# A spectral convolution: ScalarE's loop of the inverse stage covers a quarter of an image in place of a whole one

**Profile.** The page is one execution under the profiler, slowest core; times in us unless marked ns, Lnnn a source line. Parts: engine busy times, 40 slices in busy tenths (PEclk is TensorE's granted clock), DMA queues, the critical chain, the costliest instruction groups (busy, mean ns, idle before and its releaser), DMA issues.

```text
span 2446.7 us, 112768 instructions
## 1 busy us (share of the span) xinstructions
PE 2077.4 (85%) x47589; PEld 1531.1 (63%) x47589; DVE 1474.3 (60%) x2311; ACT 1438.4 (59%) x2501; POOL 566.8 (23%) x525
## 2 busy tenths in 40 slices
PE   5676767676766679999999999999999999999978
PEld 1232423232455368878778778787787787888866
DVE  0000000000177868888888878787888887888844
ACT  2232333232488657767767667676676776777733
POOL 0000000000100733333333333333333333333300
PEclk8888889898988589999999999999999999999999
DMA  9999999999843159999989899898898988999978
GB/s 395 419 420 421 421 420 421 420 421 421 274 98 65 70 191 344 361 336 360 333 327 361 328 341 347 324 364 324 326 362 327 361 327 323 365 361 363 361 275 335
DMA packets 163741, 820.47 MB, mean 335 GB/s; under 512 B 64786, under 2 KB 65292, under 8 KB 65292
## 3 DMA queue, kind: packets, MB, share of 16 engines
q1 hardware_dynamic: 163164, 818.76, 89.0%
q0 software_dynamic: 432, 0.21, 0.1%
HBM read 550.69 MB, written 268.44 MB: 335 GB/s over the span
## 4 chain that ended last, share of the span: by engine, by line
PE 70%; DMA 15%; issue 6%; ACT 5%; DVE 3%; SPq 1%; ACTq 0%; DVEq 0%; POOL 0%; POOLq 0%
PE bank L524 21%; PE bank L562 21%; DMA ring<-in_x 15%; PE bank L552 9%; PE bank L533 9%; PE bank L387 5%; PE bank L420 2%; PE bank L403 2%; DVE brest L889 1%; ACT ring L230 1%; DVE ring L894 1%; ACT xt L721 1%; SPq L250 1%; PE bank L372 1%; ACT ring L644 1%
## 5 line engine op out<-in xcount | busy, mean ns | idle before, releaser
L343 POOL COPY copies<-spec 124x504 bf16 (+1 forms) x512 | 554.9, 1113 | 1109.6 <-PE bank L533 956.8
L721 ACT COPY xt<-bank 128x512 f32<-128x512 f32 x1024 | 552.9, 589 | 395.2 <-PE bank L524 346.0
L904 DVE TENSOR_TENSOR ring<-bank,ring 128x512 f32<-128x512 f32 x1024 | 636.1, 684 | 77.7 <-PE bank L562 77.6
L524 PE MATMUL bank<-ident,ring 128*128 128x128 f32 x4096 | 578.5, 285 | 57.9 <-ACT xt L721 37.1
L562 PEld LDWEIGHTS bank<-w_two,xt 64*64 64x64 f32 x32768 | 507.8, 136 | 107.6 <-issue 107.6
L524 PEld LDWEIGHTS bank<-ident,ring 128*128 128x128 f32 x4096 | 446.2, 143 | 171.5 <-ACT xt L721 109.8
L562 PE MATMUL bank<-w_two,xt 64*64 64x64 f32 x32768 | 544.1, 221 | 9.2 <-issue 9.0
L889 DVE SCALAR_TENSOR_TENSOR brest<-b,part,bank 126x512 f32<-126x512 bf16 x512 | 362.4, 745 | 235.9 <-ACT b L726 231.4
L387 PE MATMUL bank<-ring,dft_h 128*32 128x512 f32 x2048 | 302.8, 727 | 193.9 <-DMA ring<-in_x 160.1
L199 DVE COPY spec<-bank 128x336 f32<-128x336 f32 x64 | 47.7, 745 | 605.3 <-PE bank L403 599.9
L731 ACT CAST b<-brest 126x512 bf16<-126x512 f32 x512 | 317.9, 621 | 86.1 <-DVE brest L889 77.0
(11 more groups left out here) (46 smaller groups left out, 641.9 us busy)
## 6 DMA issues: line engine op xcount, KB each, us to landing
ring<-in_x SPq DMA_DIRECT2D x512, 1024.0 KB, 8.6
out_y<-ring SPq DMA_DIRECT2D x256, 1024.0 KB, 4.8
ring<-in_k_re SPq DMA_DIRECT2D x20, 320.0 KB, 3.6
ring<-in_k_im SPq DMA_DIRECT2D x20, 320.0 KB, 4.7
dft_w<-in_t_w SPq DMA_DIRECT2D x1, 160.0 KB
inv_w<-in_t_iw POOLq DMA_DIRECT2D x1, 124.0 KB, 9.0
ident<-in_t_id SPq DMA_DIRECT2D x1, 64.0 KB
inv_h<-in_t_ih POOLq DMA_DIRECT2D x1, 63.0 KB, 11.3
```

Source lines behind the costliest of these rows:

```text
L343: pool.tensor_copy(dst, src).then_inc(copies_in, 1)
L524: last = pe.transpose(bank[half][:, P * q:P * (q + 1)], ring[:, at:at + P], ident[:])
L721: act.copy(xt[:, d % 2, half * UNIT:(half + 1) * UNIT], bank[half][:]).then_inc(xt_in, 1)
L904: dve.tensor_tensor(x_unit, sub(bank[2 + u % 4][:], 0, [[1, UW], [UW, C]]), x_unit, ALU.add).then_inc(added, 1)
```

**Old kernel.**

- median of 3 runs: 2451.24 us (2450.58 to 2455.81)
- the profiled execution: 2448.48 us, its span 2446.7 us
- TensorE matmul busy: 2077.4 us (85%)
- VectorE busy: 1474.3 us (60%)
- ScalarE busy: 1438.4 us (59%)
- mean granted TensorE clock: 0.927
- bytes moved by DMA: 820.47 MB, mean 335 GB/s
- transfers on the two instruction queues: 38 (0.62 MB) and 107 (0.88 MB)

**Reference program.**

```python
fft = jnp.fft.rfftn(points, axes=(1, 2))
idx1 = jnp.concatenate([jnp.arange(H - M1 // 2, H), jnp.arange(0, M1 // 2)])
modes = fft[:, idx1, :M2, :]
modes = jnp.einsum('xyij,bxyj->bxyi', kernel, modes)
...
spec = spec.at[:, idx1, :M2, :].set(modes)
ifft = jnp.fft.irfftn(spec, s=(H, W), axes=(1, 2))
return ifft + points @ w_lin.T + points
```

**Change tried.** Each quarter of an image has four passes of `t`. ScalarE's program of the inverse stage is written for a quarter `Q`, as TensorE's is, and its loop runs over quarters 1 to 58 in place of images 1 to 12. The last quarters stand behind it, the final four in a loop of their own. The copies, their order and the values waited for are the same. TensorE's side only gets a name for its number of quarters.

```diff
+QUARTERS = TILES // 4
...
-            END = 4 * NB
+            END = QUARTERS * NB
...
-            def take_x(b, d, half):
-                g = b * STEPS + d
-                act.wait_ge(xt_done, 2 * g + half + 1)
-                wait(act, unit_done, g - 1)
-                act.copy(xt[:, d % 2, half * UNIT:(half + 1) * UNIT], bank[half][:]).then_inc(xt_in, 1)
+            def take_x(Q, s, half):
+                act.wait_ge(xt_done, 2 * (8 * Q + s) + half + 1)
+                wait(act, unit_done, 8 * Q + s - 1)
+                act.copy(xt[:, s % 2, half * UNIT:(half + 1) * UNIT], bank[half][:]).then_inc(xt_in, 1)
...
-            def inverse(b):
-                for t in range(TILES):
+            def quarter(Q, with_groups=4):
+                for t in range(4):
                     for i in range(4):
-                        take_x(b, 2 * t + i // 2, i % 2)
-                    for part_of in (first_part, second_part):
-                        for m in range(2):
-                            group(part_of, b, 2 * t + m + AHEAD)
+                        take_x(Q, 2 * t + i // 2, i % 2)
+                    if t < with_groups:
+                        for part_of in (first_part, second_part):
+                            for m in range(2):
+                                part_of(8 * Q + 2 * t + m + AHEAD, m)
...
-            inverse(0)
-            with act.Fori(1, NB - 3) as b:
-                inverse(b)
-            for b in range(NB - 3, NB):
-                inverse(b)
+            END = QUARTERS * NB
+            quarter(0)
+            with act.Fori(1, END - 5) as Q:
+                quarter(Q)
+            quarter(END - 5, with_groups=3)
+            with act.Fori(END - 4, END) as Q:
+                quarter(Q, with_groups=0)
```

More of the change, by code:

```diff
@@ L715, in _, with first_part @@
                 take_spread(10, i)
-            def take_x(b, d, half):
-                g = b * STEPS + d
-                act.wait_ge(xt_done, 2 * g + half + 1)
-                wait(act, unit_done, g - 1)
-                act.copy(xt[:, d % 2, half * UNIT:(half + 1) * UNIT], bank[half][:]).then_inc(xt_in, 1)
-            def first_part(b, n, v):
+            def take_x(Q, s, half):
+                act.wait_ge(xt_done, 2 * (8 * Q + s) + half + 1)
+                wait(act, unit_done, 8 * Q + s - 1)
+                act.copy(xt[:, s % 2, half * UNIT:(half + 1) * UNIT], bank[half][:]).then_inc(xt_in, 1)
+            def first_part(n, v):
                 act.wait_ge(iw_done, n + 1)
@@ L726, in first_part, with second_part @@
                 act.copy(b1[:, v % 2, :], bank[6 + v % 2][0:BROWS, :]).then_inc(b1_in, 1)
-            def second_part(b, n, v):
+            def second_part(n, v):
                 act.wait_ge(brest_in, n + 1)
@@ L731, in second_part @@
                 act.copy(b2[:, v % 2, :], brest[:, v % 2, :]).then_inc(b2_in, 1)
-            def inverse(b):
-                for t in range(TILES):
+            def quarter(Q, with_groups=4):
+                for t in range(4):
                     for i in range(4):
-                        take_x(b, 2 * t + i // 2, i % 2)
-                    for part_of in (first_part, second_part):
-                        for m in range(2):
-                            group(part_of, b, 2 * t + m + AHEAD)
[L741 to L745, removed]
-            inverse(0)
-            with act.Fori(1, NB - 3) as b:
-                inverse(b)
-            for b in range(NB - 3, NB):
-                inverse(b)
+                        take_x(Q, 2 * t + i // 2, i % 2)
[3 more added lines that the diff above has]
+                                part_of(8 * Q + 2 * t + m + AHEAD, m)
+            first_part(0, 0)
+            for n in range(AHEAD):
+                if n + 1 < AHEAD:
+                    first_part(n + 1, n + 1)
+                second_part(n, n)
+            END = QUARTERS * NB
[5 more added lines that the diff above has]
+                quarter(Q, with_groups=0)
         @block.vector
```

**Predicted.** TensorE was taken to set the pace in the inverse stage. From 2451 us, 60 us for ScalarE's returns came off and 22 us for VectorE's were added, giving 2413 us, range 2388 to 2426 us.

**After the run.** The edit saved 2.6% of the run time.

The kernel with the change takes 2388.82 us (median of 4 runs, 2384.72 to 2391.06) against 2452.99 us before in the same comparison (2450.58 to 2455.81): a ratio of 0.9736, 95% interval 0.9717 to 0.9755. That is 64 us less.

The account below looks back on a forecast made before the run.

Parts of the forecast that it names:

- VectorE's returns: Inverse stage: five returns of VectorE's two-image loop, no longer hidden behind ScalarE's, delay TensorE 4 to 5 us each, 22 us.
- the case that they are free: Inverse stage: VectorE's five loop returns cost nothing once ScalarE's are gone; the kernel then takes about 2391 us.
- The main cause: Inverse stage: ScalarE's return to its loop top refetches code, so it waits 4.5 us and TensorE 3.3 us, eleven returns.
- The price of a return: Inverse stage: each of ScalarE's eleven returns costs 5.0 to 5.9 us, slower TensorE included; 60 us off the path.
- Fifty-seven short returns: ScalarE's inverse loop: the quarter-long body stays with the engine; each return under half a microsecond, absorbed by ScalarE's idle time.
- The strongest way to the other side: ScalarE's inverse loop: short body refetched every return, 46 more stops of 5 us, about 2680 us; slower overall given 0.09.

**Why the prediction was right, and which term of it failed.**

The kernel got faster by 64 us (2452.99 to 2388.82 us), inside the range that I gave, 2388 to 2426 us, but only just: two of its four runs lie under 2388 us, and the single number was 2413 us. That the median fell inside is luck. One term of the sum failed, 22 us for VectorE's returns; the 2391 us that I gave for the case that they are free was 2 us off.

**The main cause, as forecast.** The loss before was the return to the top of ScalarE's loop. At the first copy of an image, at each of the eleven returns, ScalarE waited 4.4 to 4.5 us for nothing that the profile shows, and TensorE, which sets the pace, 3.3 us behind it. The runs show that it is the return and the length of the body that it jumps back over. With ScalarE's sixteen images written out and no loop at all the kernel took 2383.0 us and no such wait was left. With a body of two images it took 2407.76 us and had five waits of 4.5 us, one for each return. With half an image it took 2388.73 us, with no wait. The instruction queue agrees: 30 transfers of code in 400 us with a body of one image, 10 with a half or a quarter, 19 written out. A body of 178 instructions stays with ScalarE; one of 354 is brought again at every return.

The traces hold the stop itself. They record the branch of a loop, which no busy time counts, and the next instruction of the same engine's program that is not work handed over earlier:

| kernel | engine, recorded instructions in a pass | us from the branch back to the next instruction | idle time of the engine |
|---|---|---|---|
| before | ScalarE, 354 | 4.76 to 4.90, at each of 11 returns | 4.4 to 4.5 us |
| ScalarE's body two images | ScalarE, 706 | 4.79 to 4.89, at each of 5 | 4.4 to 4.5 us |
| ScalarE's body half an image | ScalarE, 178 | 0.24 to 0.27, at each of 28 | none |
| with the change | ScalarE, 90 | 0.24 to 0.27, at each of 57 | none |
| with the change | VectorE, 450 | 4.41 to 4.45, at each of 5 | 1.9 us |
| the change, VectorE's return moved | VectorE, 452 | 5.72 to 5.80, at each of 5 | 5.1 us |

Where ScalarE's long loop ends and the branch is not taken, the next instruction comes 0.08 us later. The values for the semaphores are computed in the short bodies as in the long ones. So the stop belongs to the taken branch of a long body, not to an image's start or its semaphores.

The Trainium skill's page "Runtime: NRT & Kernel Launch", section "Instruction fetch mechanics", describes this: code is brought ahead in sequence, and a taken branch to a target outside the current two pages has to wait for it. The traces agree with that. The same section gives the window of engines other than TensorE as 512 instructions in blocks of 16 KiB. Here the transfers on the queue whose count changed with ScalarE's loop were 8 KB each (44 of them, 0.36 MB, with the change; the other queue kept its 38), so for that queue the measurement decides. A body of 354 instructions already stopped at each return.

**The price of a return, right.** I took 5.0 to 5.9 us for each of eleven returns, 60 us in all, where ScalarE's wait is 4.5 us and TensorE's 3.3 us. Measured over the twelve images of the loop it was 5.5 us each, 60.6 us in all (1178.80 us before, 1118.24 us with the change). The part beyond TensorE's wait is TensorE's clock. In the kernel before, the windows around one such stop are:

```profile
1259.00:1263.00 4.00, 1.21 (x10) 0.70 (x7) 2.42 (x4) 0.17 (x1) 0.00 (x0) 0.88 0.99 399
1263.00:1268.00 5.00, 4.53 (x22) 3.15 (x25) 0.79 (x2) 3.36 (x7) 1.55 (x2) 0.50 0.73 262
1268.00:1274.00 6.00, 6.00 (x156) 5.10 (x156) 4.52 (x8) 3.81 (x8) 1.04 (x2) 0.93 0.15 66
```

(stretch, length, PE, PEld, DVE, ACT, POOL busy, granted clock, DMA share, GB/s). After a stop of 3.3 us the granted clock is 0.50 for five microseconds, the lower of the two levels, 1.2 GHz. With a body of two images the clock behind the five stops was 0.50 once, 0.72 three times and 1.00 once. The image behind the stop took 95.3, 94.4 and 92.8 us at these clocks, where one without a stop takes 92.8 us: 2.5, 1.6 and no us for the clock, beside 3.5 us for each wait. So a return cost 5 us there on average.

**Fifty-seven short returns cost next to nothing, as forecast.** ScalarE goes on 0.24 us after the branch, and the changed kernel has no wait for issue on ScalarE between 1100 and 2200 us. An image takes 93.07 us with four short returns and computed semaphore values and 92.75 us with ScalarE written out: 0.3 us for both together, about 5 us in the whole kernel. The strongest way to the other side, that each short return would stop as well and make it 2680 us, did not come.

**The term that failed: VectorE's returns, 22 us.** I said that VectorE's loop, whose body is longer still, would stop 4.4 us at each of its five returns once ScalarE's no longer hid them, counted from the end of its last operation at 1163.6 us, and that TensorE would lose 4 to 5 us each time. The stop comes, five times, but VectorE stands idle only 1.9 us, 1.3 us more than it does at other tiles:

```profile
1156.18 1.41 DVE L892 SCALAR_TENSOR_TENSOR brest<-b,part,bank 126x512 f32<-126x512 bf16 x2 [0.61 <-ACT b L726]
...
1163.20 1.41 DVE L892 SCALAR_TENSOR_TENSOR brest<-b,part,bank 126x512 f32<-126x512 bf16 x2 [1.90 <-ACT b L726]
...
1168.33 1.41 DVE L892 SCALAR_TENSOR_TENSOR brest<-b,part,bank 126x512 f32<-126x512 bf16 x2
...
1174.02 1.41 DVE L892 SCALAR_TENSOR_TENSOR brest<-b,part,bank 126x512 f32<-126x512 bf16 x2 [0.57 <-ACT b L726]
```

(VectorE of the changed kernel: start, length, idle time before it.) From 1156.18 to 1174.02 us are 17.84 us for three tiles. Three plain ones take 3 x 5.75 = 17.25 us, and TensorE's own return among them some 0.2 us. So 0.4 us is lost, about 2 us in all five, not 22. From image to image it is the same: 93.35 to 93.40 us with a return of VectorE, 93.02 to 93.07 us without. The operation after is as early as if nothing had happened, since VectorE has spare time. The label "<-ACT b" at 1163.20 misleads: ScalarE's two casts began at 1161.61 us, and elsewhere VectorE starts 0.6 us after their begin, here 1.6 us. The last microsecond is the code's.

Why is the idle time so short? I had counted the stop from the end of VectorE's last operation. But what has to be passed before the return is its last wait, on ScalarE's cast that ended at 1156.96 + 1.28 = 1158.24 us; from there to 1163.20 us are 5.0 us. The trace has VectorE's branch at 1158.52 us and the next instruction of its program at 1162.97 us. The kernel before shows that the count was wrong: there the branch stood at 1160.84 us, VectorE's program went on at 1165.36 us, only 1.7 us after its last operation, and it then waited until 1168.42 us for ScalarE. ScalarE's stop in the kernel before has the same 5.0 us: its last wait ended at 1159.91 us with VectorE's sum, and its first copy came at 1164.94 us. ScalarE had one cast left to do in that time. VectorE still had additions and row parts, busy until 1161.31 us, and passed most of the stop with them. Moving VectorE's return to a place where nothing is left to do shows that its place made it cheap: with the same operations in the same order, but the return between the first sums and the additions, VectorE stood idle 5.1 us five times, and the kernel took 2420.02 us, 31 us more. The images with a return took 98.8 to 100.2 us there, those without 93.05 us. The stop itself was longer there too, 5.8 us from the branch and not 4.4, so the place at which the work runs out accounts for most of the difference and not for all. That the engine works on during the stop is in the trace: between 1158.52 and 1162.97 us VectorE of the changed kernel began two more additions and two row parts that it had been handed.

What remains open: the delay from the last wait to the first operation after the return was 5.0 us at two places and 6.2 us in the run with the return moved (4.4 and 5.8 us from VectorE's branch). What sets its exact length was not isolated, nor where between 178 and 354 instructions the limit lies for ScalarE.

**What to carry to other kernels.**

Where an "issue" wait of several microseconds repeats once in every pass of a loop, suspect the return to the loop's top. In this kernel a body of 178 instructions came back free and one of 354 cost 4.5 us of waiting and 5.5 us of time; so keep the body short on every engine that the pacing one waits for, even at the price of five times as many returns, or write it out, which was slightly better here. Where a body must be long, let the engine have work with ended waits in hand when its program reaches the return, and count the stop from the last wait before the return, not from the last operation. And price a stop of the pacing engine with the slower clock behind it, by the distance of equal events in the trace, not by the wait alone.

**What I had not expected of the hardware.**

A return whose code must be brought is not a fixed loss for an engine: VectorE's was 1.9 us of idle time in one place and 5.1 us in another, and its image took 0.3 us longer in the one and 5.7 to 7.2 us longer in the other. And equal waits of TensorE (3.35 and 3.38 us) were followed by a granted clock of 1.00 or of 0.50, within one kernel: eight transposes took 1.97 us after one and 1.14 us after the other. Which of the two comes was not explained here.
